# Attention: ScalarE squares head by head and accumulates the sums, in place of one square and a VectorE sum

## What was changed

ScalarE no longer squares all 1024 columns in one instruction. It issues eight squares of 128 columns, one for each head of q and of k, and each writes its sum over the columns into one column of `ss` through `accum_out`. VectorE's `tensor_reduce` is gone with the semaphore `squared`. GpSimd waits on the same semaphore as before, `summed_sq`, which ScalarE now raises; the bias adds of VectorE wait on it too, and ScalarE waits for GpSimd to have read `ss` before it writes it again.

```diff
--- before.py
+++ after.py
@@ -525,7 +525,7 @@
 
         q_proj, k_proj, v_proj = sem("q_proj"), sem("k_proj"), sem("v_proj")
         q_biased, k_biased, v_copied = sem("q_biased"), sem("k_biased"), sem("v_copied")
-        squared, summed_sq, ms_ready, inv_ready = sem("squared"), sem("summed_sq"), sem("ms_ready"), sem("inv_ready")
+        summed_sq, ms_ready, inv_ready = sem("summed_sq"), sem("ms_ready"), sem("inv_ready")
         cos_part, sin_part, rotated, normed = sem("cos_part"), sem("sin_part"), sem("rotated"), sem("normed")
         q_turned, k_turned, qT_copied, kT_copied = sem("q_turned"), sem("k_turned"), sem("qT_copied"), sem("kT_copied")
         ck_placed, scored, maxed, s_shifted = sem("ck_placed"), sem("scored"), sem("maxed"), sem("s_shifted")
@@ -740,8 +740,11 @@
                     if has(s0, g, 0):
                         wait(act, q_biased, s + 1)
                         wait(act, k_biased, s + 1)
-                        wait(act, summed_sq, s)
-                        nc.scalar.activation(squares, qk_b, ACT.Square).then_inc(squared, 1)
+                        wait(act, ms_ready, s)
+                        for h in range(2 * G):
+                            last = nc.scalar.activation(squares[:, h * HD:(h + 1) * HD], qk_b[:, h * HD:(h + 1) * HD], ACT.Square,
+                                                        accum_out=ss[:, h:h + 1])
+                        last.then_inc(summed_sq, 1)
                         wait(act, v_proj, s + 1)
                         nc.scalar.activation(v_sb[g], bank_v[:, :], ACT.Copy).then_inc(v_copied, 1)
             tiles(act, tile)
@@ -766,9 +769,6 @@
                         split(t)
                     if has(s0, g, 1):
 
-                        wait(dve, squared, s)
-                        wait(dve, ms_ready, s - 1)
-                        nc.vector.tensor_reduce(ss, heads(squares, 2 * G), AX_X, ALU.add).then_inc(summed_sq, 1)
                         r = rot[(g + 1) % 2]
                         wait(dve, cos_part, s)
                         wait(dve, sin_part, s)
@@ -799,7 +799,7 @@
 
                         if isinstance(t, int) and t == 0 and g < 2:
                             dve.wait_ge(bias_loaded[g], 32 if g == 0 else 32 * (ST - 1))
-                        wait(dve, squared, s)
+                        wait(dve, summed_sq, s)
                         wait(dve, sin_part, s)
                         wait(dve, q_proj, s + 1)
                         nc.vector.tensor_tensor(qk_b[:, 0:GW], bank_q[:, :], mem["qk_bias"][:, 0, g * GW:(g + 1) * GW],
```

## What the kernel has to compute

```python
def rmsnorm(x, w):
    return x * jax.lax.rsqrt(jnp.mean(x * x, axis=-1, keepdims=True) + EPS) * w

q = (hidden_states @ Wq + bq).reshape(B, S, NH, HD).transpose(0, 2, 1, 3)     # NH = 16, HD = 128
q = apply_rope(rmsnorm(q, qn_w), pos)
lk = (hidden_states @ Wlk + blk).reshape(B, S, NH, HD).transpose(0, 2, 1, 3)
lk = apply_rope(rmsnorm(lk, kn_w), pos)
lv = (hidden_states @ Wlv + blv).reshape(B, S, NH, HD).transpose(0, 2, 1, 3)
ls = jnp.einsum('bhsd,bhtd->bhst', q, lk) * scale                             # then softmax, times lv, times Wo
```

## The kernel as it stood

| what | value |
|---|---|
| time, median of 3 | 929.8 us |
| profiled execution, its own time | 925.89 us |
| its span in the trace | 923.9 us |
| TensorE busy | 842.4 us (91%) |
| VectorE busy | 685.8 us (74%) |
| GpSimd busy | 598.7 us (65%) |
| ScalarE busy | 459.0 us (50%) |
| squares of the 64 steps (L744) | first starts at 56.1 us, last at 629.4 us |

### One profiled run, no edit

How to read it: one execution, slowest core, us unless ns; L and a number is a source line. 1 busy time by engine, 2 the same in 40 slices (tenths; PEclk the granted TensorE clock), 3 DMA queues, 4 the chain that set the end, 5 groups by cost and what they waited for, 6 DMA issues and landing times. The chain is left out here.

```text
span 923.9 us, 17695 instructions
## 1 busy us (share of the span) xinstructions
PE 842.4 (91%) x5581; PEld 703.6 (76%) x5588; DVE 685.8 (74%) x1582; ACT 459.0 (50%) x1007; POOL 598.7 (65%) x777
## 2 busy tenths in 40 slices
PE   2879999999999999999999999998889988899980
PEld 1658888888888888888888888886675667799970
DVE  5768798898887887988888879885373668555556
ACT  0524555545554545555455455554344656366643
POOL 3067877877878878778788787784071277344432
PEclk9979999999999999999999999999799999999996
DMA  9750012021021020220220201502440012244454
GB/s 318 282 172 7 30 35 64 0 63 57 6 63 52 10 63 2 60 63 0 63 57 6 63 26 37 130 18 96 117 141 1 13 52 81 87 119 126 121 177 137
DMA packets 56941, 69.60 MB, mean 75 GB/s; under 512 B 5687, under 2 KB 51431, under 8 KB 56007
## 3 DMA queue, kind: packets, MB, share of 16 engines
q1 hardware_dynamic: 50054, 58.23, 21.4%
q0 software_dynamic: 3472, 9.35, 2.7%
q10 hardware_dynamic: 3376, 1.54, 0.6%
HBM read 37.61 MB, written 31.50 MB: 75 GB/s over the span
## 5 line engine op out<-in xcount | busy, mean ns | idle before, releaser
L616 PE MATMUL psum<-w_split,x_parts 128*128 128x512 f32 x1152 | 300.0, 406 | 3.0 <-PEq L197 3.0
L616 PEld LDWEIGHTS psum<-w_split,x_parts 128*128 128x128 f32 x1152 | 211.7, 192 | 42.4 <-issue 3.6
L868 POOL TENSOR_TENSOR arena<-arena,rot_s 128x256 f32<-128x256 f32 x128 | 157.7, 1252 | 71.6 <-issue 37.8
L744 ACT ACTIVATE arena<-arena 128x1024 f32<-128x1024 f32 x64 | 67.9, 1061 | 127.1 <-DVE arena L828 127.1
L879 POOL TENSOR_TENSOR stats<-stats 128x8 f32<-128x8 f32 x64 | 123.2, 1925 | 5.0
L883 POOL TENSOR_TENSOR arena<-arena,stats 128x1024 f32<-128x1024 f32 x64 | 122.2, 1910 | 5.0
L644 PE MATMUL psum<-wo,arena 128*128 128x256 f32 x512 | 123.0, 384 | 1.4 <-ACT arena L739 1.4
L724 ACT ACTIVATE arena<-psum 64x128 f32<-64x128 f32 x256 | 69.2, 270 | 68.6 <-PE psum L661 66.2
L644 PEld LDWEIGHTS psum<-wo,arena 128*128 128x128 f32 x512 | 93.5, 193 | 11.9 <-ACT arena L739 1.8
L833 DVE TENSOR_TENSOR arena<-arena,rot_c 128x1024 f32<-128x1024 f32 x64 | 78.4, 1225 | 8.5
L771 DVE TENSOR_REDUCE stats<-arena 128x8 f32<-128x1024 f32 x64 | 77.6, 1212 | 0.0
(11 more groups left out here) (268 smaller groups left out, 1656.9 us busy)
## 6 DMA issues: line engine op xcount, KB each, us to landing
routed_rows<-wds_raw SPq DMA_DIRECT2D x17, 1032.0 KB, 6.5
arena<-routed_rows SPq DMA_DIRECT2D x39, 129.0 KB
arena<-y_rows SPq DMA_DIRECT2D x8, 512.0 KB, 4.5
x<-in_x SPq DMA_DIRECT2D x1, 2048.0 KB, 9.1
wo<-in_Wo SPq DMA_DIRECT2D x1, 2048.0 KB, 16.1
arena<-in_Wq SPq DMA_DIRECT2D x1, 2048.0 KB, 20.8
arena<-in_Wlk SPq DMA_DIRECT2D x1, 2048.0 KB, 17.3
arena<-in_Wlv SPq DMA_DIRECT2D x1, 2048.0 KB, 7.5
```

Source lines behind the costliest of these rows:

```text
L616: last = nc.tensor.matmul(bank[:, :], xs[:, k, :], w_split[:, i, part, k, g * GW:(g + 1) * GW], start=n == 0, stop=n == 5)
L744: nc.scalar.activation(squares, qk_b, ACT.Square).then_inc(squared, 1)
L868: last = nc.gpsimd.tensor_tensor(halves(part[:, i]), halves(src[:, i, :, 0:ROT])[:, :, ::-1, :], mem["rot_s"][:, i, :].rearrange("p (a b) ...
```

## Timing with the edit

Run time went up by 2.8%.

The changed kernel takes 956.08 us (median of 4 runs, 952.91 to 957.63) against 929.87 us of the kernel before: ratio 1.0277, 95% interval 1.0249 to 1.0304, that is 26.2 us slower. The profiled execution took 956.54 us, its span is 954.4 us.

What follows compares the result with a forecast made beforehand. The prediction took TensorE to bound the attention stage, busy 98.93 of 100 us. ScalarE's added 2.1 us per step less 0.9 left 1.2 us, over some 62 steps 74 us: 1000 us, range 950 to 1065.

Steps and rivals of the forecast that it cites:

- TensorE bounds the attention, and the squares stand on the way to it.: Attention stage: TensorE busy 98.93 of 100 us; ScalarE's squares stand in order ahead of the copies of v, q and k.
- Eight squares take 2.2 to 3.7 us, likeliest 3.2, that is 2.1 us more.: ScalarE, per attention step: one 1.06 us square becomes eight, at least 2.2 us from a 0.27 us row, plus unpriced sums.
- 0.9 us of it are taken up by slack and VectorE's earlier start.: Per attention step, 0.9 us comes off the 2.1 us added on ScalarE, leaving 1.2 us.
- some tenths: Slack before the score matmuls: none in the step shown, in others the k copy ends some tenths of a microsecond early.
- The step that the prediction looked at: Attention step whose k copy ends at 312.50 and whose score matmul, after waiting for it, starts at 312.60: no slack.
- the prediction's own sum: Attention: 2.1 us more per step, less 0.9, makes 1.2 us per step; over some 62 steps 74 us.
- Little of VectorE's freed 1.21 us reaches the end.: VectorE, per attention step: most becomes idle time waiting for GpSimd; perhaps half a microsecond gained where its next operation came late.
- GpSimd's later sums, counted once with the rest.: GpSimd in the attention gets its sums up to 1 us later, in parallel with ScalarE's delay, so not added again.
- The strongest case against, 930 us: Small squares overlap, cost about 1.2 us more, slack and VectorE's freed time absorb it; within 0.2% had chance 0.08.

## Review

### Why the direction was right and the size wrong

**The main cause.** The change is slower because each of the eight squares with `accum_out` brings a second instruction that reads the accumulator out (187 ns, about 0.09 us of it not hidden), and ScalarE issues all of them ahead of the copies of q and k for which TensorE waits, the engine that bounds the attention. With the eight squares kept and only `accum_out` dropped the kernel took 926.9 us against 956.1 us. With all eight squares and read-outs kept, but moved behind the copies (which takes the squares' wait for the bias add away from ahead of the copies too), it took 934.9 us. Taken one after the other, from 930.4 us on, leaving out VectorE's sum gave 8.0 us back, the splitting cost 4.4 and the read-outs cost 29.2. The prediction was 1000 us, 70 us slower; the kernel became 26.2 us slower.

| ScalarE's squares | they take | VectorE's sum | time, us | step time, us | four steps, us |
|---|---|---|---|---|---|
| one of 1024 columns (before) | 1.06 us | yes | 930.4 | 9.10 | 36.59 |
| one of 1024 columns | 1.06 us | no | 922.4 | 9.00 | 36.14 |
| eight of 128, no sums | 1.71 us | no | 926.9 | 9.03 | 36.15 |
| eight of 128 with sums (after) | 2.45 us | no | 956.1 | 9.52 | 38.13 |
| eight of 128 with sums | 2.45 us | yes | 961.5 | 9.63 | 38.54 |

All of these squares stand ahead of the copies. The step time is the distance of VectorE's first and last bias add of k, divided by 63; the last column is the same distance over four steps around 300 us, since the steps repeat in fours (the four groups of heads of a tile). The second, third and fifth kernel are measured beside the first; the fourth was measured beside 929.9 us.

**TensorE bounds the attention, and the squares stand on the way to it.** Right. TensorE was busy 98.93 of 100 us and fell to 95.86, with its wait for the k copy at the score matmuls risen from 6.7 to 30.1 us over the run. The granted clock was 1.00 in that stretch both times, so the lower busy share there isn't a clock.

**"Eight squares take 2.2 to 3.7 us, likeliest 3.2, that is 2.1 us more."** This is the step that failed, by size. The eight with their sums took 2.45 us, and ScalarE was held 1.40 us longer, not 2.1. The 2.2 us were eight times the 0.27 us of a 64x128 copy from PSUM. Four of those copies in a row do start 0.28 us apart, with no overlap, but the squares of 128 columns overlap: one takes 293 ns, the next starts 0.20 us after its start, and eight plain ones took 1.71 us, below that bound. The read-outs overlap too, so that each pair took 0.30 us and not 0.48; the eight of them added 0.74 us, where the likeliest value of the prediction left 1.0 for the sums. The Trainium skill, "ScalarE: Activation LUTs", section "What ACT_TABLE_LOAD costs", gives an activation with immediate operands 186 ns plus 0.833 ns per column and lets neighbours overlap by about 93 ns. For the squares the trace agrees: that makes 293 ns for 128 columns, 293 is what one takes, and 94 ns of it lie under the next. For the 64x128 copies it doesn't: they take 270 ns and don't overlap.

**"0.9 us of it are taken up by slack and VectorE's earlier start."** About right: of the 1.40 us per step 0.42 reached the step time (9.10 to 9.52), so 0.98 were taken up. The prediction looked at one step, in which the matmuls wait for the copy, and gave the others "some tenths" of slack. They have more. With one square and no sum on VectorE the k copy ended 0.78, 0.78, 0.89 and 1.98 us before the score matmuls started, in four steps in a row. They start 0.10 us after the copy where they wait for it, so 0.7 to 0.8 us are free in three of four steps and 1.9 us in the fourth. The 0.65 us of splitting stay inside that, and four steps take 36.15 us in place of 36.14. The next 0.74 us go beyond it in three of four steps: steps of 8.72, 8.68, 8.82 and 9.92 us become steps of 9.40, 9.41, 9.40 and 9.92 us. That is 0.50 us per step in the mean, and in each step about what the 1.39 us of all the added work exceed its slack by. The step that the prediction looked at is the one with no slack, because VectorE is held up in it (see below). With the measured 1.40 in place of 2.1 the prediction's own sum would have been 0.5 us per step, about 31 us over 62 steps, against 26.2 measured; with 2.1 it gave 1.2 us per step and 74 us.

**"Little of VectorE's freed 1.21 us reaches the end."** Right as a share, but not as nothing: leaving the sum out alone, at the price of wrong norms, brought 922.4 us, 8.0 us less than the 930.4 before, and beside the eight squares the sum cost 5.4 us. That is about a tenth of a microsecond of 1.21 per step. The rest is idle time, as forecast: VectorE's wait for GpSimd's rotary product grew from 14.5 to 69.3 us.

**How the sum reached the end.** The prediction has VectorE gain where its next operation waits for GpSimd, and the gain came by another way. With the sum in place, a VectorE product of 128x256 runs beside GpSimd's product over 1024 columns in 32 of the 64 steps. In one of four steps it takes 1.80 us in place of 0.42, and from 120 us on each of the 14 steps with 1.80 us, and no other, is followed by a wait of the score matmuls of 0.36 us. With the sum and the eight squares together the product takes 1.25 us in one of four steps, and the wait there is 1.03 us in place of 0.62. Without the sum the two hardly meet. That this overlap is the price of the sum is read from the traces; no kernel takes it alone away.

**GpSimd's later sums, counted once with the rest.** They weren't late at all: the last square ends before GpSimd has finished its rotary product, and GpSimd's wait for VectorE's sum, 28.6 us before the change, is gone. In the kernel with the squares moved behind, GpSimd does wait for them, 97.5 us over the run, and that kernel still took 934.9 us.

**The strongest case against, 930 us** (the squares cost only 1.2 us more and slack takes it up): its first half came close, 1.40 us; its second did not hold, since in three of four steps the slack ended at 0.7 to 0.8 us.

### What to carry to other kernels

Moving a reduction from an engine with spare time onto one that feeds the bound engine is priced by where it stands in that engine's order, not by busy shares: ScalarE was only 50% busy over the whole run, yet 1.40 us more ahead of the copies cost 26 us, and the same work behind them 4.5. Find the slack at the point where the bound engine waits, and in each step of the pattern by which the steps repeat (here 0.7 to 0.8 us in three of four and 1.9 us in the fourth): one step, or the mean, can mislead. In these runs work below the slack was free and work above it counted in full in the steps that it reached. Price a row of small instructions by the distance of their starts, in a row of the same kind, and not by the duration of one, and count an `accum_out` as a second instruction.

### What the runs showed of the hardware

- An accumulating activation on ScalarE is two instructions in the trace: 128x128 square 293 ns, read-out of the accumulator 187 ns. Pairs start 0.30 us apart, plain squares of the same size 0.20 us apart. Copies of 64x128 out of PSUM, 0.27 us each, start 0.28 us apart.
- One square of 128x1024 took 1.06 us, eight plain ones of 128x128 together 1.71 us: 0.09 us more for each further instruction.
- VectorE's product of 128x256 with both inputs in SBUF took 0.42 us alone and 1.80 us where it started 0.38 us after GpSimd's product over 1024 columns (1.90 us): it ended 0.28 us after that one. The Trainium skill, "SBUF — State Buffer", section "Who interferes with whom", says that a VectorE instruction with two SBUF inputs contends with a GpSimd instruction that reads SBUF. The trace agrees: in the changed kernel, where the two no longer coincide, this product takes 424 to 427 ns in all 64 steps.
